# Swin block: Q and K of the first band as three rounded products, scores shifted in PSUM, and a new order of all engines

## The diff under test

Q and K of band 0 are made by the three rounded products as those of band 1 are. For this, `xT_hi` and `xT_lo` get a slot for each band, ScalarE rounds band 0 too (`round_x(.., 0)`) and VectorE makes its low part (`split_x(.., 0)`). `shift_scores` adds bias and mask in place in PSUM, takes the maximum from PSUM and writes only the difference to SBUF. Q of band 0 and V of band 0 move to the other bank. All four engines get a new order of the pieces of a step. In the diff, the old order in `step` of ScalarE, VectorE and TensorE (its removed lines) is left out, as it is in the listing above.

```diff
@@ -89,8 +89,8 @@
         rstd2 = sb("rstd2", [TOK, TILES])
 
         xT = sb("xT", [C, 2, BANDS, WINDOWS, HALF])
-        xT_hi = sb("xT_hi", [C, 1, BAND], F32R)
-        xT_lo = sb("xT_lo", [C, 1, BAND], F32R)
+        xT_hi = sb("xT_hi", [C, 2, BAND], F32R)
+        xT_lo = sb("xT_lo", [C, 2, BAND], F32R)
         qd = sb("qd", [C, BANDS, 2, BAND])
         kT = sb("kT", [C, BANDS, BAND])
         oT = sb("oT", [C, TILES, BANDS, COLS])
@@ -214,7 +214,7 @@
         gelu_loaded = sem("gelu_loaded")
         gelu_done = sems("gelu_done", BANDS * CHUNKS)
 
-        V_BANK, Q_BANK, K_BANK = (0, 1), (0, 0), (0, 0)
+        V_BANK, Q_BANK, K_BANK = (1, 1), (1, 0), (0, 0)
 
         def qkvo_psum(bank):
             return psum[:, QKVO_BANK + bank, :]
@@ -321,9 +321,10 @@
                                    row[:, :].unsqueeze(1).to_broadcast([TOK, TILES, C]), ALU.add).then_inc(ready, 1)
 
             def step(n):
-                if fresh(n + 2):
-                    wait(pool, var1_ready, upto(n + 2))
-                    power(rstd1, ve1, rstd1_ready)
+                if has(n - 2):
+                    if n >= steps + 1:
+                        wait(pool, xn2_ready[1], upto(n - 2))
+                    add_row(n - 2, stream, brow_fc2, x1_biased)
                 if has(n):
                     wait(pool, x_loaded[n % STEPS], dma_count(n % STEPS, n // STEPS))
                     if has(n - 4):
@@ -337,10 +338,9 @@
                     normalise_probs(0)
                     wait(pool, inv_ready[1], upto(n))
                     normalise_probs(1)
-                if has(n - 1):
-                    if n >= steps:
-                        wait(pool, xn2_ready[1], upto(n - 1))
-                    add_row(n - 1, stream, brow_fc2, x1_biased)
+                if fresh(n + 3):
+                    wait(pool, var1_ready, upto(n + 3))
+                    power(rstd1, ve1, rstd1_ready)
             pool.wait_ge(var1_ready, 1)
             power(rstd1, ve1, rstd1_ready)
             pool.wait_ge(back_loaded, 7 * 16)
@@ -387,7 +387,7 @@
                 last.then_inc(xT_copied[h], 1)
 
             def round_x(k, band):
-                act.activation(xT_hi[:, 0, :].rearrange("c (w n) -> c w n", n=N),
+                act.activation(xT_hi[:, band, :].rearrange("c (w n) -> c w n", n=N),
                                xT[:, k % 2, band, :, 0:N], ACT.Copy).then_inc(xT_rounded[band], 1)
 
             def copy_x2(h):
@@ -417,69 +417,73 @@
                 act.activation(table_probe[:, :], parity_one[:, 0:1], ACT.Gelu).then_inc(gelu_loaded, 1)
 
             def step(n):
...
                 if has(n + 2):
                     wait(act, xT_made[1], upto(n + 2))
                     copy_x(n + 2, 1)
+                if has(n + 1):
+                    wait(act, k_made[1], upto(n + 1))
+                    copy_k(1)
+                if has(n - 1):
+                    wait(act, fc1_made[4], upto(n - 1))
+                    gelu(4)
+                    wait(act, fc1_made[7], upto(n - 1))
+                    gelu(7)
+                if has(n + 1):
+                    copy_v()
+                if has(n + 2):
                     wait(act, xT_made[0], upto(n + 2))
                     copy_x(n + 2, 0)
...
+                    wait(act, xT_copied[0], upto(n + 2))
+                    round_x(n + 2, 0)
+                if has(n + 1):
+                    if n < 0:
+                        wait(act, scores_shifted[0], upto(n + 1))
                     exp(0)
+                if has(n + 2):
+                    round_x(n + 2, 1)
+                if has(n + 1):
+                    wait(act, scores_shifted[1], upto(n + 1))
+                    exp(1)
                 if has(n + 2):
                     wait(act, q_made[0], upto(n + 2))
                     copy_q(0)
...
+                if has(n):
+                    wait(act, x2T_made[0], upto(n))
+                    copy_x2(0)
                 if has(n + 2):
...
+                    if n < 0:
+                        wait(act, k_made[0], upto(n + 2))
+                    copy_k(0)
+                if has(n):
+                    wait(act, x2T_made[1], upto(n))
+                    copy_x2(1)
+                if has(n + 1):
+                    copy_probsT(n + 1, 0)
+                if has(n):
+                    wait(act, fc1_made[0], upto(n))
+                    gelu(0)
+                    wait(act, fc1_made[1], upto(n))
+                    gelu(1)
+                if has(n + 1):
+                    copy_probsT(n + 1, 1)
+                if has(n):
+                    wait(act, fc1_made[3], upto(n))
+                    gelu(3)
+                    gelu(2)
+                if has(n + 1):
+                    wait(act, o_made[1], upto(n + 1))
+                    copy_o(1)
+                    copy_o(0)
+                if has(n):
+                    wait(act, fc1_made[5], upto(n))
+                    gelu(5)
+                    wait(act, gelu_loaded, upto(n - 1))
                     load_gelu_table()
+                    wait(act, fc1_made[6], upto(n))
+                    gelu(6)
+                if has(n + 2):
+                    wait(act, q_made[1], upto(n + 2))
+                    copy_q(1)
             run_steps(step)
 
         @block.vector
@@ -538,16 +542,16 @@
                 raw_stats(stream[:, k % STEPS, :, :], raw2, 0, TILES).then_inc(raw2_done, 1)
 
             def shift_scores(k, band):
-                sc = scores[:, band, :, :, :].rearrange("p f w m -> p f (w m)")
-                rows = scores[:, band, :, :, :].rearrange("p f w m -> p (f w) m")
-                mx = row_max[:, band, :, :].rearrange("p f w -> p (f w)")
+                made = scores_psum(band)
+                biased = made.rearrange("p f (w m) -> p f w m", m=N)
+                mx = row_max[:, band, :, :]
                 last_band = int(k % STEPS == STEPS - 1 and band == BANDS - 1)
-                dve.tensor_tensor(sc, scores_psum(band), bias_rel[:, last_band, :, :, :].rearrange("p f w m -> p f (w m)"),
+                dve.tensor_tensor(made, made, bias_rel[:, last_band, :, :, :].rearrange("p f w m -> p f (w m)"),
                                   ALU.add).then_inc(scores_biased[band], 1)
                 wait(dve, scores_biased[band], upto(k))
-                dve.tensor_reduce(mx, rows, AX_X, ALU.max).then_inc(max_done[band], 1)
+                dve.tensor_reduce(mx, biased, AX_X, ALU.max).then_inc(max_done[band], 1)
                 wait(dve, max_done[band], upto(k))
-                dve.tensor_tensor(rows, rows, mx.unsqueeze(2).to_broadcast([128, 2 * WINDOWS, N]),
+                dve.tensor_tensor(scores[:, band, :, :, :], biased, mx.unsqueeze(3).to_broadcast([128, 2, WINDOWS, N]),
                                   ALU.subtract).then_inc(scores_shifted[band], 1)
 
             def inverse_sums(k, band):
@@ -567,7 +571,7 @@
                 dve.tensor_copy(*v_copy(1)).then_inc(v_copied[1], 1)
 
             def split_x(k, band):
-                hi, lo = (part[:, 0, :].rearrange("c (w n) -> c w n", n=N) for part in (xT_hi, xT_lo))
+                hi, lo = (part[:, band, :].rearrange("c (w n) -> c w n", n=N) for part in (xT_hi, xT_lo))
                 dve.tensor_tensor(lo, xT[:, k % 2, band, :, 0:N], hi, ALU.subtract).then_inc(xT_split[band], 1)
 
             def split_x2(h):
@@ -615,69 +619,68 @@
                               ALU.add).then_inc(brow_ready, 1)
 
             def step(n):
...
                 if has(n):
                     wait(dve, scores_made[1], upto(n))
                     shift_scores(n, 1)
                 if has(n - 1):
                     wait(dve, rstd2_ready, upto(n - 1))
                     normalise(xn2, stream[:, (n - 1) % STEPS, :, :], mean2, rstd2, xn2_ready, 0)
...
                 if has(n):
                     wait(dve, exp_done[0], upto(n))
                     inverse_sums(n, 0)
+                if has(n + 1):
+                    if n < 0:
+                        wait(dve, xT_rounded[0], upto(n + 1))
+                    split_x(n + 1, 0)
                 if has(n - 2):
                     wait(dve, fc2_made[1], upto(n - 2))
                     if n >= steps + 1:
                         wait(dve, x1_biased, upto(n - 2))
                     add_to_stream(n - 2, 1, out_added)
+                    wait(dve, fc2_made[0], upto(n - 2))
+                    add_to_stream(n - 2, 0, out_added)
+                if has(n - 1):
+                    normalise(xn2, stream[:, (n - 1) % STEPS, :, :], mean2, rstd2, xn2_ready, 1)
                 if has(n):
                     wait(dve, exp_done[1], upto(n))
                     inverse_sums(n, 1)
...
+                if has(n - 1):
+                    wait(dve, x2T_copied[0], upto(n - 1))
+                    split_x2(0)
                     wait(dve, x2T_copied[1], upto(n - 1))
                     split_x2(1)
...
+                if has(n):
+                    wait(dve, v_made[1], upto(n))
```

(193 more changed lines are left out.)

26 lines of the change are left out of this document (removed).

## The program it belongs to

```python
shortcut = x
h = _ln(x, g1, b1)
h = jnp.roll(h, (-SS, -SS), axis=(1, 2))          # SS = 3
xw = _win_part(h)                                 # (2048, 49, 128)
qkv = xw @ w_qkv + b_qkv
q, k, v = [t.reshape(-1, N, NH, HD).transpose(0, 2, 1, 3) for t in jnp.split(qkv, 3, axis=-1)]
attn = jnp.einsum('whnd,whmd->whnm', q * HD ** (-0.5), k)
attn = attn + bias[None]
attn = attn.reshape(B, NW, NH, N, N) + MASK[None, :, None]
attn = jax.nn.softmax(attn.reshape(-1, NH, N, N), axis=-1)
out = jnp.einsum('whnm,whmd->whnd', attn, v)
out = out.transpose(0, 2, 1, 3).reshape(-1, N, C) @ w_proj + b_proj
h = _win_rev(out)
h = jnp.roll(h, (SS, SS), axis=(1, 2))
x = shortcut + h
h2 = _ln(x, g2, b2)
h2 = jax.nn.gelu(h2 @ w_fc1 + b_fc1, approximate=False) @ w_fc2 + b_fc2
return x + h2
```

## Where the time went without the edit

| | before |
|---|---|
| median of three runs | 2976.29 us (2975.44 to 2977.2) |
| profiled execution | 2974.32 us, span 2972.7 us, granted clock 0.997 |
| PE (TensorE) busy | 2932.2 us, 99% |
| DVE (VectorE) busy | 2578.3 us, 87% |
| ACT (ScalarE) busy | 2260.8 us, 76% |
| POOL (GpSimd) busy | 1299.7 us, 44% |
| chain that ended last | PE 97%, DVE 2% |

### Profiler output for the unedited kernel

How to read it: one execution, slowest core, us unless ns; L and a number is a source line. 1 busy time by engine, 2 the same in 40 slices (tenths; PEclk the granted TensorE clock), 3 DMA queues, 4 the chain that set the end, 5 groups by cost and what they waited for, 6 DMA issues and landing times.

```text
span 2972.7 us, 119245 instructions
## 1 busy us (share of the span) xinstructions
PE 2932.2 (99%) x51984; PEld 2726.2 (92%) x51984; DVE 2578.3 (87%) x7463; ACT 2260.8 (76%) x4482; POOL 1299.7 (44%) x775
## 2 busy tenths in 40 slices
PE   6999999999999999999999999999999999999998
PEld 5999999999999999999999999999999999999997
DVE  7888888888888888888888888888888888888885
ACT  4777777777777777777777777777777777777775
POOL 3444444444444444444444444444444444444442
PEclk8999999999999999999999999999999999999999
DMA  2111111111111111111111111111111111111110
GB/s 52 41 35 40 35 40 35 40 37 38 37 38 40 35 40 36 41 35 40 35 40 35 40 36 40 36 39 40 35 39 37 40 35 40 35 40 35 40 24 23
DMA packets 217569, 111.77 MB, mean 38 GB/s; under 512 B 15094, under 2 KB 216790, under 8 KB 217046
## 3 DMA queue, kind: packets, MB, share of 16 engines
q1 hardware_dynamic: 215523, 103.16, 13.6%
q10 hardware_dynamic: 1523, 1.01, 0.1%
HBM read 52.73 MB, written 51.38 MB: 35 GB/s over the span
## 4 chain that ended last, share of the span: by engine, by line
PE 97%; DVE 2%; ACT 0%; POOL 0%; issue 0%; DMA 0%; SPq 0%; POOLq 0%; DVEq 0%
PE psum L767 26%; PE psum L725 10%; PE psum L727 8%; PE psum L726 8%; PE psum L693 7%; PE psum L746 7%; PE psum L708 7%; PE psum L753 7%; PE psum L700 6%; PE psum L732 6%; PE psum L720 6%; DVE xn L530 0%; ACT hT L413 0%; DVE row_max L548 0%; DVE scores L545 0%
## 5 line engine op out<-in xcount | busy, mean ns | idle before, releaser
L317 POOL TENSOR_TENSOR rstd<-ve,minus_half 112x7 f32<-112x7 f32 x256 | 381.1, 1489 | 1076.6 <-DVE ve L525 1076.6
L767 PEld LDWEIGHTS psum<-wfc,hT 128*112 128x112 f32 x7168 | 799.1, 177 | 38.9 <-issue 19.3
L767 PE MATMUL psum<-wfc,hT 128*112 128x128 f32 x7168 | 803.4, 273 | 1.4 <-ACT hT L413 1.4
L413 ACT ACTIVATE hT<-psum,bias_h 128x392 f32<-128x392 f32 x1024 | 575.5, 608 | 246.1 <-PE psum L727 246.1
L313 POOL TENSOR_TENSOR probs<-probs,row_inv 128x784 f32<-128x784 f32 x256 | 388.9, 1520 | 570.9 <-DVE row_inv L559 564.2
L564 DVE TENSOR_TENSOR stream<-psum,stream 112x512 f32<-112x512 f32 (+1 forms) x512 | 307.2, 609 | 204.2 <-PE psum L753 183.3
L725 PE MATMUL psum<-x2T_hi,wfc_hi 128*128 128x392 f32 x1024 | 397.2, 388 | 2.8 <-DVE x2T_lo L575 1.3
L727 PE MATMUL psum<-x2T_lo,wfc_hi 128*128 128x392 f32 x1024 | 349.3, 341 | 0.3 <-issue 0.3
L726 PE MATMUL psum<-x2T_hi,wfc_lo 128*128 128x392 f32 x1024 | 348.5, 340 | 0.1
L395 ACT ACTIVATE x2T_hi<-psum 128x336 fp32r<-128x336 f32 (+1 forms) x256 | 127.2, 497 | 254.8 <-PE psum L700 254.8
L400 ACT ACTIVATE qd<-psum,bias_q,parity_one 128x392 f32<-128x392 f32 x512 | 316.0, 667 | 5.8 <-PE psum L727 3.8
(11 more groups left out here) (78 smaller groups left out, 5707.3 us busy)
## 6 DMA issues: line engine op xcount, KB each, us to landing
x_in<-in_x SPq DMA_DIRECT2D x224, 168.0 KB
out<-stream SPq DMA_DIRECT2D x224, 168.0 KB
x_in<-in_x SPq DMA_DIRECT2D x224, 17.5 KB
out<-stream SPq DMA_DIRECT2D x224, 17.5 KB
x_in<-in_x SPq DMA_DIRECT2D x224, 10.5 KB
out<-stream SPq DMA_DIRECT2D x224, 10.5 KB
x_in<-in_x SPq DMA_DIRECT2D x32, 96.0 KB
out<-stream SPq DMA_DIRECT2D x32, 96.0 KB
```

The costliest lines, as they stand in the source:

```text
L317: pool.tensor_tensor(rstd[:, :], ve[:, :], minus_half[:, :], ALU.pow).then_inc(ready, 1)
L413: act.activation(hT[:, chunk, band * BAND:(band + 1) * BAND], tok_psum(c)[:, 0:BAND], ACT.Gelu, bias=bias_h[:, chunk:chunk + 1]).then_inc( ...
L767: last = pe.matmul(tok_psum(h)[0:TOK, (t - t0) * C:(t - t0 + 1) * C], hT[:, chunk, t * TOK:(t + 1) * TOK], wfc2[:, chunk, :], start=chunk ...
```

## Measured

Run time went down by 0.65%.

| | before | after |
|---|---|---|
| median | 2975.86 us (four runs, 2975.3 to 2977.2) | 2956.89 us (four runs, 2955.1 to 2959.69) |
| profiled execution | 2974.32 us, span 2972.7 us | 2959.69 us, span 2958.0 us |
| PE busy | 2932.2 us, 99% | 2909.0 us, 98% |
| DVE busy | 2578.3 us, 87% | 2658.3 us, 90% |
| ACT busy | 2260.8 us, 76% | 2305.8 us, 78% |

The ratio is 0.9935, 95% interval 0.9922 to 0.9947: 19 us faster. The chain that ended last still lies 97% on PE.

A forecast was written before the change was run, and what follows sets the result against it. The prediction took TensorE to bound the kernel through all 128 steps, with VectorE off the path. From 2976 us it took 31 us for the rounded products and added 5 us for new waits: 2950 us, likely between 2922 and 2985.

The forecast's parts named there:

- The bound: All 128 steps: TensorE bounds the kernel, busy 99% of the span, as long as VectorE still delivers in time.
- The saving of the rounded products: Q and K of band 0: two triples at 0.54 us replace two float32 products at 0.66 us, saving 31 us.
- changes between small and wide matmuls: TensorE's order: a first rounded product behind small matmuls takes 0.38 us, usually 0.18; about as many such changes, counted zero.
- What is given back: TensorE: some 5 us of the gain expected back in new short waits.
- The wait that it named: TensorE's weight loads before Q of band 1: the 22 us waiting for the attention output's copy stays.
- VectorE's load: VectorE: one more split per step, 0.56 us or 72 us in all, off the path; about 2650 us busy, 90%.
- PSUM is no slower: VectorE's score passes: reading PSUM costs nothing visible; the pass with a PSUM operand takes 961 ns.
- its strongest way to a slower kernel: Slower in-place PSUM passes and VectorE's queue make TensorE wait 0.5 us a step: 64 us lost, about 3009 us; slower: 0.17.
- The danger that it named: Behind the scores, band 0's low part, the previous step's last additions and the first hidden product's split queue on VectorE.
- The sum: Whole kernel: 2976 - 31 + 5 = 2950 us, likely 2922 to 2985; faster by over 0.2%: 0.75.

## Review

### Why the prediction was right, and where it was not

**The cause of the outcome.** The kernel became 19 us faster because TensorE, which sets the length of every step, has 0.24 us less work in each of 128 steps, 31 us in all, and gives back some 12 us of that: in attention it pauses for its next instructions, 13.5 us in the profiled execution against 1.0 before. With float32 products put back for Q and K of band 0, and nothing else, the kernel took 2977.5 us, the time of the kernel before.

**The bound: right.** It said that TensorE sets every step and that a saving on it is a saving of time. The chain is 97% on PE before and after, and the undisturbed step fell by the pieces that PE lost.

**The saving of the rounded products: right.** It put two triples against two float32 products at 0.24 us a step, 31 us in all. In the changed kernel Q and K of band 0 take 1.07 us against 1.33 us before; with float32 products in the new order they take 1.32 us and the kernel takes 2977.5 us, against 2956.9 us with the triples. The whole undisturbed step went from 22.74 to 22.50 us, 31 us in 128 steps. It had counted the changes between small and wide matmuls as zero: they saved 0.18 us and cost 0.14 us.

**What is given back: the term that was mis-sized.** It allowed 5 us for new short waits. The wait that it named, of TensorE's weight loads for the copy of the attention output, stayed as it said, 22.1 us before and 22.9 us after. The steps' excess over the undisturbed length grew from 2.0 to 15.7 us in 120 steps, 14 us more, and hardly any of it is a wait for another engine: the pauses inside attention at the borders of its 256-entry instruction chunks went from 1.0 to 13.5 us. The new order puts band 0's scores, 128 entries in 0.88 us, shortly ahead of attention, 256 entries in 1.32 us, with only two hidden products and eight transposes between. TensorE then runs through a chunk in about 3.2 us, before the next can be used: in the pauses it went on 1.26 to 1.51 us after the packet with the next chunk had landed. Where band 0's scores were made by half as many matmuls, the gaps fell to 1.1 us and the kernel took 2937.4 us; where the same number was taken from band 1's scores, far from attention, 7.0 us of gaps stayed and it took 2945.6 us.

The Trainium skill, in "Runtime: NRT & Kernel Launch", section "Instruction fetch mechanics", says that PE's instructions come in blocks of 16 KiB, 256 instructions, fetched by a DMA queue while the current block runs, and that the cost of a border is mostly hidden. The traces agree on the block: 408 packets for 104,480 entries. That the cost is hidden held before (1.0 us in attention) and less so after: 13.5 us are 0.5% of the span, but the 12.5 us more are 40% of the 31 us that TensorE's work fell by.

**VectorE's load: right in size, right that it is off the path.** It forecast that VectorE would be busy for 2650 us, 90% of the span; measured 2658.3 us, 90%. The second split made 64 us of the 80 us more.

**PSUM is no slower: right, but its value was missed.** The prediction took the shift in PSUM as neutral, and its strongest way to a slower kernel was that PSUM passes might be slow. The passes take 979, 975 and 974 ns there. The danger that it named, VectorE late behind band 0's scores, was real, but on the other side. It is the shift in SBUF that the new order cannot bear: with it the kernel takes 3029.5 us, because band 0's subtraction, with both inputs in SBUF, meets GpSimd's two bias additions and takes 2.53 instead of 0.97 us. Where only band 1, which meets no GpSimd work, was shifted in SBUF the kernel took 2951.4 us. The old order had kept the two apart: there none of the 256 subtractions overlaps an instruction of GpSimd, and they average 975 ns. So the reordering and the move to PSUM belong together: new order, new banks and float32 products, with the shift in SBUF, took 3047.2 us.

The Trainium skill, in "SBUF — State Buffer", section "SBUF: two separate sides", says that VectorE with two SBUF inputs and GpSimd reading SBUF contend for one pair of ports, held for the whole instruction while the other blocks. The trace agrees: 2.53 us for a pass of 0.97 us, ending 0.83 us after GpSimd's addition, and GpSimd's next addition at 2.85 instead of 2.11 us.

**The sum.** It forecast 2976 - 31 + 5 = 2950 us; measured 2956.9 us. Of the two profiled executions the first 120 steps differ by 15 us (29 us less work, 14 us more excess), as do the whole spans, 2972.7 and 2958.0 us. The medians lie 19 us apart: the changed kernel's profiled execution was the slowest of its four, and that of the kernel before, 2974.3 us, lies under all four of its others. So the 14 us of excess are those of a slow execution; by the medians 12 us of the 31 were given back.

**What stays open.** The size of the gaps: three programs with one TensorE order (the changed kernel, and those with the shift of one or of both bands in SBUF) had 13.5, 8.0 and 9.4 us of them, and with float32 products it was 6.7 us. The 20.6 us between the kernel with float32 products and the changed one are thus not arithmetic alone: the undisturbed step differs by 0.20 us, 26 us in 128 steps, and some 7 us fewer gaps with float32 products take part of that away. The runs do not say how much of the gaps a given order must pay.

### What to carry to other kernels

Where TensorE is the bound, add up the chain's pieces of one undisturbed step and compare it with the mean step; an excess that no semaphore explains, shown as "issue", is worth numbering by 256 entries against the instruction queue's packets, and dense runs of tiny matmuls are the place to look: with fewer entries in the run ahead of attention the gaps went, with fewer entries elsewhere half of them stayed. Before reordering VectorE against GpSimd, look for passes with two SBUF inputs that the old order kept clear of GpSimd's work: here moving one input to PSUM freed them at no cost in time (974 against 975 ns). A part of a change that looks neutral by its own durations may be what the rest of it needs.

### What was not expected of the hardware

- Where TensorE paused for a chunk of 256 instructions, it went on 1.26 to 1.51 us after the packet of 16 KB had landed, and it crossed no border sooner than 1.23 us after it (1.19 us in the kernel before); the packets themselves took 1.1 us (median). In the changed kernel 256 entries pass in about 3.2 us between band 0's scores and the middle of attention.
- A VectorE pass of 0.97 us over two SBUF inputs grew to 2.53 us beside GpSimd's additions of 2.1 us; the same pass with one input in PSUM stayed at 0.97 us in the same place. A VectorE pass over two SBUF inputs that started 0.16 us before GpSimd's multiplication kept its own time, and GpSimd's pass took 1.71 instead of 1.53 us.
- A float32 product of 392 columns took 0.66 us, three rounded ones 0.54 us; the first instruction group behind a block of small matmuls cost 0.14 us (transposes) to 0.20 us (rounded products) more.
